# A post-norm attention block on one core: banks of their own for the first queries and keys, group 0's slots stacked first, idle products and another order in the tail

## The diff under test

In the head, q and k of the first sequence come from `w_first`, whose columns are ordered so that the channels of slots 0 and 1 (group 0) stand in the first 32 rows; each product has its own bank (`mx_ps[0]`, `mx_ps[1]`). Group 0's slots are stacked by twelve transfers of 32 KB, the other slots by twelve of 96 KB after them; `maxima` waits for the first set at unit 0 and for the second at unit 10. The bias arrives as one row, is reordered on one partition by ten copies, and turned into columns by four transposes. x is transposed into two banks, and ScalarE and VectorE copy half each. A first activation on ScalarE that needs no x stands ahead of it. The reordering of `w_q` and `w_k` and the loads of the small vectors and `w_proj` move to ScalarE, behind its stacking. `q_st[0]` is cleared by one memset, and the row clearing by transfer is left out for the first two sequences.

In the tail, TensorE does 5, 9 and 2 idle products of zeros (512 columns, bf16) into a bank that nobody reads, ahead of the projection, of x1's transposes and of the feed-forward products; the order of these becomes key 0, gate 0, key 1, output 0, gate 1, output 1.

```diff
-HEAD_ORDER = "xT q k v wT bp".split()
+HEAD_ORDER = "v wT bp".split()
...
@@ SP @@
             sp.dma_start(x_in[0][:, :, :], x_d[0]).then_inc(xin_loaded[0], 16)
-            load_bias(sp, b_q, 0, b_q_loaded)
-            sp.wait_ge(row_consts, 2)
-            sp.wait_ge(q_zeroed, 2)
-            clear_rows(0)
-            stack_part(sp, 0, 0, 0)
+            sp.dma_start(b_row[:, :], b_attn[0:2 * C].rearrange("(a n) -> a n", a=1)).then_inc(b_row_loaded, 16)
+            sp.wait_ge(row_consts, 1)
             sp.wait_ge(k_zeroed, 1)
             sp.dma_start(k_st[0][MAX_BAND::MAX_STEP, :, :], neg_one[:, :]).then_inc(ones_stacked[0], 16)
-            stack_part(sp, 0, 1, 0)
-            stack_part(sp, 0, 2, 0)
             for w, wd in enumerate((W_r, W_k, W_v)):
                 sp.dma_start(w_ffn[:, w, :], wd).then_inc(w_loaded, 16)
+            first_slots(sp, 0, 0)
+            first_slots(sp, 1, 0)
+            first_slots(sp, 0, 2)
+            first_slots(sp, 1, 2)
+            other_slots(sp, 0, 0)
...
@@ new: stacking of some slots @@
+        def stack_piece(eng, which, part, slots, done):
+            st, part_of, zeroed = ((q_st[0], q_part, q_zeroed), (k_st[0], k_part, k_zeroed))[which]
+            eng.wait_ge((high, mid, low)[part][which], 1)
+            eng.wait_ge(zeroed, 1)
+            rows = slice(slots[0] * P // STACKED, (slots[-1] + 1) * P // STACKED)
+            for band, band_part in enumerate((Q_PARTS, K_PARTS)[which]):
+                if band_part == part:
+                    eng.dma_start(st[band::BANDS, slots[0]:slots[-1] + 1, :], part_of[rows, part, :]).then_inc(done, 16)
...
@@ TensorE, head @@
-            x_transposed(-1, 0)
-            pe.wait_ge(w_qk_ready, 4)
-            queries(-1)
-            keys(-1)
+            pe.wait_ge(b_rows_ready, 10)
+            for i in range(4):
+                last = pe.transpose(pv_ps[:, i:i + 1], b_turn[:, i, :], ident[0:1, 0:1])
+            last.then_inc(b_turned, 1)
+            pe.wait_ge(xin_loaded[0], 16)
+            for half in range(2):
+                for t in half_tiles(half):
+                    last = pe.transpose((sh_ps, ex_ps[0])[half][:, t * P:(t + 1) * P], x_in[0][:, t, :], ident[:, :])
+                last.then_inc(x_turned[half], 1)
+            pe.wait_ge(xT_first, 2)
+            for i, w in enumerate(w_first):
+                pe.wait_ge(w_first_ready, 3 * i + 3)
+                mm(mx_ps[i][:, :], w[:, :], xT[:, :], start=True, stop=True).then_inc(first_full[i], 1)
             values(-1)
...
@@ TensorE, tail @@
+            def turn_idle(times):
+                for _ in range(times):
+                    mm(ex_ps[2][:, :], idle[:, 0:P], idle[:, :], start=True, stop=True)
...
+            turn_idle(5)
             for half in range(2):
                 pe.wait_ge(ynT_half, half + 1)
...
+            turn_idle(9)
             for half in range(2):
                 pe.wait_ge(x1_done, last_b * NT + half_tiles(half).stop)
...
+            turn_idle(2)
+            tail_ffn_in(0)
+            tail_gate(0)
+            tail_ffn_in(1)
+            tail_ffn_out(0)
+            tail_gate(1)
+            tail_ffn_out(1)
...
@@ ScalarE, head @@
             act.dma_start(w_in[:, :], w_attn).then_inc(w_in_loaded, 16)
-            load_bias(act, b_k, 1, b_k_loaded)
-            copy("xT", -1, xT[:, :])
+            act.wait_ge(idle_ready, 1)
+            act.activation(idle_copy[:, :], idle[:, 0:1], ACT.Copy)
+            act.wait_ge(x_turned[0], 1)
+            act.activation(xT[:, 0:HALF], sh_ps[:, 0:HALF], ACT.Copy).then_inc(xT_first, 1)
+            act.wait_ge(b_cols_ready, 1)
+            first_highs(0)
+            first_highs(1)
             mids(0, -1, 0)
             mids(1, -1, 0)
+            first_slots(act, 0, 1)
+            first_slots(act, 1, 1)
+            other_slots(act, 0, 1)
+            other_slots(act, 1, 1)
...
@@ VectorE, head @@
+            dve.memset(idle[:, :].bitcast(U32), 0).then_inc(idle_ready, 1)
+            dve.memset(q_st[0][:, :, :].bitcast(U32), 0).then_inc(q_zeroed, 1)
+            dve.wait_ge(b_row_loaded, 16)
...
+            dve.wait_ge(w_in_loaded, 16)
+            for i in range(2):
+                first_order(w_first[i][:, :], w_in[:, i * C:(i + 1) * C], w_first_ready)
+            dve.wait_ge(b_turned, 1)
+            dve.tensor_copy(b_cols[:, :], pv_ps[:, 0:4]).then_inc(b_cols_ready, 1)
+            dve.wait_ge(x_turned[1], 1)
+            dve.tensor_copy(xT[:, HALF:T], ex_ps[0][:, HALF:T]).then_inc(xT_first, 1)
             first_rests(0)
+            first_rests(1)
             first_lows(0)
             first_lows(1)
```

More of the change, by code:

```diff
@@ L45 @@
 BANDS = 8
+FIRST_SLOTS = 2
 MAX_BAND, MAX_STEP = len(Q_PARTS), 32
@@ L160, in block_kernel @@
         ident = sb("ident", [P, P])
+        idle = sb("idle", [P, T], BF16)
+        idle_copy = sb("idle_copy", [P, 1], BF16)
+        w_first = [sb(f"w_first{i}", [P, C]) for i in range(2)]
+        b_row = sb("b_row", [1, 2 * C])
+        b_turn = sb("b_turn", [1, 4, C])
+        b_cols = sb("b_cols", [P, 4])
         mask_wide = sb("mask_wide", [P, T])
@@ L293, in wait_read, with first_slots, other_slots @@
             wait(eng, sh_read, SHARED_USES[b, name])
[L295 to L302, removed]
+        def stack_piece(eng, which, part, slots, done):
[6 more added lines that the diff above has]
+                    eng.dma_start(st[band::BANDS, slots[0]:slots[-1] + 1, :], part_of[rows, part, :]).then_inc(done, 16)
+        def first_slots(eng, which, part):
+            stack_piece(eng, which, part, range(FIRST_SLOTS), first_stacked)
+        def other_slots(eng, which, part):
+            stack_piece(eng, which, part, range(FIRST_SLOTS, STACKED), (q_stacked, k_stacked)[which])
         def stack_part(eng, which, part, b):
@@ L451, in maxima @@
                 b, group, u = place(unit)
-                if unit % PER_SEQ == 0:
-                    wait(pe, q_stacked, b * Q_DMAS + Q_DMAS)
+                if unit == 0:
+                    wait(pe, first_stacked, FIRST_DMAS)
+                if unit == STEPS or unit and unit % PER_SEQ == 0:
+                    wait(pe, q_stacked, q_dmas(b + 1))
                     wait(pe, k_stacked, b * K_DMAS + K_DMAS)
@@ L581, in _, with tail_ffn_in, tail_gate @@
                 last.then_inc(x1T_half, 1)
-            for half in range(2):
-                cols = half_cols(half)
+            def tail_ffn_in(half):
                 pe.wait_ge(mixed_half, 2 * half + 1)
-                mm(kT_ps[half][:, 0:HALF], w_ffnT[:, 1, :], mixT[1][:, cols], start=True, stop=True
+                mm(kT_ps[half][:, 0:HALF], w_ffnT[:, 1, :], mixT[1][:, half_cols(half)], start=True, stop=True
                    ).then_inc(kT_half, 1)
+            def tail_gate(half):
                 pe.wait_ge(mixed_half, 2 * half + 2)
@@ L591, in _, with tail_ffn_out @@
                 last.then_inc(r_half, 1)
-            for half in range(2):
+            def tail_ffn_out(half):
                 pe.wait_ge(kact_half, half + 1)
@@ L873, in _ @@
-            dve.memset(q_st[0][:, STACKED // 2:STACKED, :].bitcast(U32), 0).then_inc(q_zeroed, 1)
-            dve.wait_ge(b_q_loaded, 64)
+                    dve.tensor_copy(b_turn[:, 2 + i, half].rearrange("r (d g i) -> r d g i", d=HD, g=SLOTS),
+                                    b_row[:, i * C:(i + 1) * C][:, half].rearrange("r (i g d) -> r d g i", d=HD, g=SLOTS)
+                                    ).then_inc(b_rows_ready, 1)
+            dve.wait_ge(w_in_loaded, 16)
+            for i in range(2):
+                first_order(w_first[i][:, :], w_in[:, i * C:(i + 1) * C], w_first_ready)
```

101 lines of the change are left out of this document (58 added, 43 removed).

## The program it belongs to

```
qkv = x @ w_attn + b_attn ; q, k, v = split(qkv)          # 16 heads of 8 channels
att = softmax(causal(q k^T / sqrt(8))) ; y = att v
x = layernorm(x + y @ w_proj + b_proj)
xr, xk = mu * x + (1 - mu) * previous_row(x)              # mu_r, mu_k
out = layernorm(x + sigmoid(xr W_r^T) * (relu(xk W_k^T)^2 W_v^T))
```

## Baseline

| | |
|---|---|
| median of 3 runs | 335.95 us (335.88 to 336.27) |
| profiled execution | 338.15 us, of which the span from first to last instruction is 336.4 us |
| PE busy | 285.6 us (85%) |
| DVE busy | 281.1 us (84%) |
| ACT busy | 250.9 us (75%) |
| POOL busy | 211.7 us (63%) |

### One profiled run, no edit

One profiled execution on the slowest core, in us unless ns is written; L12 is line 12 of the kernel. 1 busy time (PEld: TensorE's weight loads), 2 busy tenths in 40 slices (PEclk: granted clock), 3 DMA queues, 4 the chain that ended last, 5 costly groups with the idle time before them and its releaser, 6 DMA issues.

```text
span 336.4 us, 7733 instructions
## 1 busy us (share of the span) xinstructions
PE 285.6 (85%) x2423; PEld 118.3 (35%) x2423; DVE 281.1 (84%) x1278; ACT 250.9 (75%) x499; POOL 211.7 (63%) x356
## 2 busy tenths in 40 slices
PE   3448888999799989998999799978999898879652
PEld 1202332335244424442344235343434352323341
DVE  3359884999999999999999899999999999940565
ACT  2200793779897989798979888999889887678240
POOL 8200282449588867887688748875888588356622
PEclk9999995899999999999999979999999999987957
DMA  2470041115111521143114411242115200010011
GB/s 59 121 144 2 20 128 49 36 38 141 52 32 34 148 80 34 33 130 96 35 34 117 110 33 34 65 123 77 32 46 134 81 4 1 3 54 14 1 31 31
DMA packets 33137, 20.49 MB, mean 61 GB/s; under 512 B 7432, under 2 KB 33096, under 8 KB 33096
## 3 DMA queue, kind: packets, MB, share of 16 engines
q1 hardware_dynamic: 31928, 19.02, 21.5%
q10 hardware_dynamic: 1168, 0.98, 1.3%
HBM read 4.72 MB, written 2.10 MB: 20 GB/s over the span
## 4 chain that ended last, share of the span: by engine, by line
DVE 33%; POOL 23%; PE 15%; issue 12%; ACT 6%; SPq 4%; DMA 3%; ACTq 2%; POOLq 0%; DVEq 0%
DVE masked L781 22%; POOL probs L1018 8%; PE pv_ps L491 4%; POOL mixT L1083 4%; PE ex_ps L475 3%; PE sh_ps L431 3%; DMA k_st<-k_part 2%; ACT probs L620 2%; POOL x_res L1059 2%; SPq L310 2%; POOL rstd L1069 2%; POOL kact L1087 2%; DVE stats L815 2%; SPq L339 2%; ACT x L661 2%
## 5 line engine op out<-in xcount | busy, mean ns | idle before, releaser
L781 DVE CUSTOM_DVE_ANT_0 masked<-mx_ps,mask_wide 128x384 f32<-128x384 f32 (+3 forms) x512 | 217.8, 481 | 12.8 <-PE mx_ps L460 11.9
L620 ACT ACTIVATE probs<-ex_ps 128x512 f32<-128x512 f32 x320 | 172.9, 606 | 35.0 <-PE ex_ps L475 34.5
L460 PE MATMUL mx_ps<-k_st,q_st 64*128 64x384 bf16 (+3 forms) x512 | 110.4, 318 | 12.9 <-DMA k_st<-k_part 7.3
L475 PE MATMUL ex_ps<-q_st,k_st 64*128 64x128 bf16 (+3 forms) x512 | 106.1, 312 | 11.7 <-DMA q_st<-m_turn 6.6
L1018 POOL TENSOR_SCALAR_AFFINE_SELECT probs<-probs 128x512 f32<-128x512 f32 x128 | 80.2, 639 | 38.3 <-ACT probs L620 38.0
L491 PE MATMUL pv_ps<-probs,vals 128*32 128x512 f32 (+3 forms) x1024 | 98.9, 461 | 2.6 <-DVE y_rows L799 1.7
L475 PEld LDWEIGHTS ex_ps<-q_st,k_st 64*128 64x128 bf16 x512 | 34.2, 96 | 99.7 <-ACT probs L620 67.3
L460 PEld LDWEIGHTS mx_ps<-k_st,q_st 64*128 64x128 bf16 x512 | 35.1, 96 | 33.3 <-DVE m_max L781 17.7
L781 DVE DVE_READ_ACCUMULATOR2_ANT m_max<- 128x1 f32 x512 | 42.5, 83 | 0.0
L491 PEld LDWEIGHTS pv_ps<-probs,vals 128*32 128x32 f32 x1024 | 20.9, 110 | 34.2 <-issue 24.8
L1026 POOL CAST m_part<-m_max 128x16 bf16<-128x16 f32 x32 | 6.3, 198 | 31.5 <-DVE m_max L781 31.5
(11 more groups left out here) (122 smaller groups left out, 323.3 us busy)
## 6 DMA issues: line engine op xcount, KB each, us to landing
q_st<-q_part SPq DMA_DIRECT2D x48, 128.0 KB
k_st<-k_part SPq DMA_DIRECT2D x42, 128.0 KB, 2.4
x_in<-in_L_attn_x_dram SPq DMA_DIRECT2D x8, 256.0 KB, 2.8
q_st<-m_turn SPq DMA_DIRECT2D x128, 2.0 KB
x_res<-in_L_attn_x_dram SPq DMA_DIRECT2D x8, 256.0 KB, 2.8
out_dram<-o_sb SPq DMA_DIRECT2D x7, 256.0 KB, 2.5
k_st<-k_part ACTq DMA_DIRECT2D x6, 128.0 KB, 4.0
q_st<-zero_b SPq DMA_DIRECT2D x8, 32.0 KB
```

Source lines behind the costliest of these rows:

```text
L460: last = mm(ps[:, at:at + n], q_st[b % 2][side, slot, t * P:(t + 1) * P], k_st[b % 2][side, slot, 0:n], start=True, stop=True)
L475: last = mm(ps[:, at:at + n], k_st[b % 2][side, slot, t * P:(t + 1) * P], q_st[b % 2][side, slot, t * P:T], start=True, stop=True)
L620: act.activation(dst, src, ACT.Exp, scale=SCALE).then_inc(exp_done, 1)
L781: last = dve.tensor_tensor_reduce(out=masked[unit % len(masked)][:, at:at + n], in0=mx_ps[unit % MX_BANKS][:, at:at + n], in1=mask_wide[:, ...
```

## Forecast, written ahead of the run

Bound: a hand-over ladder at the head, TensorE then VectorE in the tail, TensorE at half rate at both ends. Head 3.0 plus tail 2.6 gives 5.6 us off, 330.3 us for plain runs; range 328.3 to 332.7.

## Timing with the edit

Run time went down by 1.2%.

The changed kernel takes 331.48 us (median of 4 runs, 330.78 to 333.42), the kernel before 336.11 beside it: a ratio of 0.9882 (95% interval 0.9847 to 0.9916). That is 4.6 us between the medians and 4.0 us by the ratio. The profiled executions differ by more, 336.4 and 329.9 us of span, because that of before lay 2 us above its median (338.15 us of device time against 336.11) and that of after at it (331.62 against 331.48). A profile of one execution has to be read with that in mind here. The medians of two kernels in the experiments' table (no idle products, early head again) leave out one execution each that ran in a slower state of the chip.

What follows compares the result with a forecast made beforehand.

Steps and rivals of the forecast that it cites:

- The two terms: Predicted gains at the kernel's two ends: 3.0 us from the head and 2.6 us from the tail, 5.6 us in all.
- Head, up to the q product: Kernel start until the first q product begins: predicted 8.6 us, 2.1 later than before, because bias work stands ahead.
- t0: Start time of the first q product in the head: 6.46 us before, predicted 8.6, bounds 6.6 and 10.9.
- The rival of slow copies: Head: one-partition reordering copies on VectorE are slow; at 0.57 us each they eat both gains; chance 0.04.
- Bias row and transposes: Head: bias row lands at 4.5 us, and its four transposes on TensorE take 0.9 us.
- Behind the q product: Head, from q product's start to first maxima: 9.9 us predicted against 15.0 before, bounds 9.3 and 12.
- pieces: Head: 32 KB stacking transfers land 2.2 us after issue; rival, 4.0 us as before, 1.8 lost, chance 0.12.
- the ladder of 15.0: Head before the change: hand-overs from the q product's start at 6.46 to the first maxima at 21.47, 15.0 us.
- Cover: Group 0's ten units hide the later arrival of other slots and vectors, with a margin of 0.5 to 1 us.
- Tail: Last products to the end: idle products keep TensorE's clock up and the new order helps, giving 2.6 us.
- The clock in the middle: Rival: one more clock drop in the middle gives 331.2 us, one less 329.4; chance 0.12.

Runs made afterwards that it cites:

- no idle products: The changed kernel without its sixteen idle products in the tail, the new order of products kept; 333.12 us, ratio 0.9915 to the kernel before.
- early head again: Second run of the changed kernel with GpSimd's clearing delayed, x transposed ahead of the bias and xT copied ahead of the weights; 327.51 us, ratio 0.975.
- the second set of runs: The changed kernel run once more, unaltered, as yardstick beside other variants; 332.72 us, ratio 0.9907 to the kernel before.
- GpSimd's clearing moved: The changed kernel, but GpSimd clears the values only when both halves of xT are copied; 330.5 us, ratio 0.9809 to the kernel before.
- the head alone: The kernel before with only the changed head, the tail being the old one; 334.1 us, ratio 0.9922 to the kernel before.
- the tail alone: The kernel before with only the changed tail (idle products and order); 332.96 us, ratio 0.9896 to the kernel before.
- the early head: The changed kernel with GpSimd's clearing delayed, x transposed ahead of the bias and xT copied ahead of the weights; 327.97 us, ratio 0.978.

## Review

### Why the prediction was right, and where it was not

- **The time** lay in the range, at a gain of 4.0 to 4.6 us for 5.6. The two terms came out at 0.55 and 2.52 us, 3.1 together, and the second set of runs (0.9907) shows no more than that. What the first profiles had beyond it lies in the first sequence, whose length varies with the clock, and which the sum left out. The two terms alone would have given 333.0 us (336.11 less 3.1), above the range: that the time lies inside is in part luck.
- **Head, up to the q product: the failed step.** The prediction had ten copies of 0.15 us and six hidden ones, so t0 = 8.6. The copies alone were nearer 0.1 us, but they met GpSimd's memsets, and t0 was 11.23. The head gave 0.55 us at the first maxima, not 3.0. The price came from a row that no long memset touched: the four reordering copies of before run at 4.18 to 4.9, and the next long memset begins only at 5.05, as GpSimd's timeline shows:

```profile
4.15 0.52 POOL L1114 MEMSET mask_wide<- 128x512 f32 x1
...
5.05 1.81 POOL L1100 MEMSET vals<- 128x2048 f32 x1
```

  The sign was in that row all the same: its first two copies took 0.54 and 0.45 us, ending within 0.1 us of the short memset's end at 4.67, and its last took 0.20. The rival of slow copies (0.57 us each) had the place right and the mechanism wrong. The Trainium skill, "SBUF — State Buffer", section "Who interferes with whom", says that VectorE's copies in certain modes and GpSimd's instructions lock a shared pair of ports for a whole instruction, and that the later one stands still. The trace agrees: pairs that take 0.29 us with the memsets moved took 1.83 to 1.89 beside them. VectorE's own memset (from 1.56) ran beside GpSimd's (from 2.40) without loss: it took 1.76 us, as it did at 16.87 in the kernel before, when GpSimd stood idle.
- **Bias row and transposes.** The first copy of the row starts at 4.37, predicted 4.5. The four bias transposes take 0.56 us, predicted 0.9.
- **Behind the q product.** 9.69 us, predicted 9.9: own banks (1.7 us by the run where k waits) and pieces (2.8 us by the run with whole transfers, sized at 1.8) make most of the 5.3 us by which the ladder of 15.0 got shorter. The Trainium skill, "DMA: Bandwidth & Descriptors", section "Rules for kernel authors", would have joined the pieces; the measurement decides against it here, since the first maxima wait for the first quarter of the bytes alone.
- **Cover.** TensorE waited 0.31 us at unit 10 (27.23 in its timeline) for the other slots, and VectorE did not wait: TensorE's margin, put at 0.5 to 1 us, was used up, and only its lead over VectorE covered the rest.
- **Tail.** 2.52 us, predicted 2.6. The idle products gave 1.67 on top of the order, the order 0.85 at half rate and 0.17 at the full one.
- **The clock in the middle**, a rival priced at about 1 us, was mis-sized: the first sequence alone varies by 2 to 4 us, most of it with the clock. In the two first profiles it went the change's way by 3.3 us and stood in for what the head lacked.

Open: what lengthens the issue on SP that the last section shows, and whether the two halves of the change add up.

### What to carry to other kernels

A duration read where two engines hardly meet is no price for a place where they do: before moving copies on VectorE, look at what GpSimd does in those very microseconds. If a wait for memsets is the cause, moving the memsets can cost nothing: the first maxima came 3.4 us earlier than in the changed kernel, 4.7 with the order of the head put right as well. Where TensorE sits below its full rate at the start of a dense loop, idle products ahead of it can pay for themselves; all of it together ran in 325.48 us, 3% below the kernel before.

### What the runs showed that was not expected

The issue of one of three stacking transfers on SP took far longer than 0.6 us in some profiles. The timelines of SP, of before and of the run with GpSimd's clearing moved, against that of the head alone:

```profile
42.78 3.03 SPq L310 DMA_DIRECT2D k_st<-k_part  x3
```

```profile
40.78 2.79 SPq L331 DMA_DIRECT2D k_st<-k_part  x3
```

```profile
43.26 1.82 SPq L331 DMA_DIRECT2D k_st<-k_part  x3
```

The same three issues together take 3.03, 2.79 and 1.82 us. SP issues the transfers of the first sequence's next maxima (q_st<-m_turn) behind them, and TensorE's logits wait for these. TensorE's timelines, of before and of the head alone:

```profile
51.23 0.60 PE L475 MATMUL ex_ps<-q_st,k_st 64*128 64x512 bf16 x1 [1.49 <-DMA q_st<-m_turn]
```

```profile
50.66 0.39 PE L500 MATMUL ex_ps<-q_st,k_st 64*128 64x512 bf16 x1 [0.42 <-DMA q_st<-m_turn]
```

TensorE waits 1.49 us in before, 1.26 in the run with GpSimd's clearing moved and 0.42 in the head alone. In the first two the clock falls in that very wait, at 50.6 and 48.9. In the tail alone and in both profiles of the early head the three issues took 2.29 to 2.55 us and TensorE waited 0.70 to 1.01 us there, without a fall; that goes with the extra length of those rows in the table above. In the other nine profiles the issues took 1.81 to 1.85 us and the wait was 0.42 or 0.43. So the long issue came in both profiles of the old head, in three of the four with GpSimd's clearing moved, and in none of the eight others: it may belong to the kernel more than to the execution. It is not the clearing transfer (the second of the kernels shown has none), and no run here settles what it is.
